# A convolution moved into the first attention's block, and experts' answers summed inside the experts' blocks

## The diff under test

The convolution's stage becomes a class `Filter`, whose steps each engine runs inside the first attention's block. The second group norm is done in two parts, images 0 to 3 (part 1) and 4 to 15 (part 2); `xin` lies in the memory of `probs`, and the filter's banks are those of scores, `keyed` and `out`. The steps of the first attention are started on images 0 to 3, and the rest of the filter is placed among the slots -22, -16 and -10. The experts' stages get an object `following`: after m2 it loads and adds the first pair's answers inside the experts' block, and the second attention loads the second pair's at its start; after m3 it is the whole combine, in which VectorE adds the second answers instead of GpSimd, images are written over the memory of `found`, and two banks and a spare one take the place of eight. `wait_ge(spare_stored)` moves from the load of the router to the storing of pads. The methods of `Filter` that are not shown hold the instructions of the old stage.

```diff
+    def group_stats(self, dve, part):
+        source = self.keep.x1 if part else self.xin
+        mean, _, images = self.of_part[part]   # 0: all of x; 1: images 0 to 3 of x1; 2: images 4 to 15
+        if part == 2:
+            dve.wait_ge(self.rstd_ready, 2)
+        for i in range(IMAGES)[images]:
...
 def attention_stage(...):
+        ahead, rest = (range(-32, -10), range(-10, slots.stop)) if first else (range(0), slots)
                 # sync
-                if answers is not None:
-                    load_answers(0)
+                if first:
+                    filtered.load(sp)
                 if router:
+                    load_answers(1)
                     router.load(sp)
...
                         for q in due(g, -46):
-                            if q > 0:
+                            if q > 1:
                                 load_answers(q)
                 # gpsimd
+                if first:
+                    filtered.set_constants(pool)
+                    filtered.invert(pool, 0)
...
+                    filtered.invert(pool, 1)
                 for g in slots:
+                    if first and g == rest.start:
+                        filtered.invert(pool, 2)
...
                         for q in due(g, -31):
-                            add_answers(q)
+                            if q > 0:
+                                add_answers(q)
                 # vector
                 if first:
+                    filtered.group_stats(dve, 0)
+                    filtered.set_taps(dve)
+                    filtered.filter_rows(dve, 0)
+                    filtered.filter_columns(dve, 0)
+                    filtered.group_stats(dve, 1)
+                    filtered.filter_rows(dve, 2)
                     norm_first_images(0)
                     place_weights()
+                    filtered.filter_columns(dve, 1)
                 else:
+                    stats_in(0, (0, 1))
+                    stats_in(0, (2, 3))
+                    aggregate(0, 0)
                     place_weights()
                     keep_bias()
                 for g in slots:
+                    if first and g == -22:
+                        filtered.filter_columns(dve, 2)
+                    if first and g == -16:
+                        filtered.filter_columns(dve, 3)
+                    if first and g == rest.start:
+                        filtered.group_stats(dve, 2)
                 # scalar
+                if first:
+                    filtered.normalize(act)
+                act.wait_ge(*weights.here)
                 for g in slots:
                 # tensor
                 if first:
+                    pe.wait_ge(filtered.group_ready, 1)
+                    filtered.group_means(pe, 0)
+                    filtered.sum_rows(pe)
+                    filtered.group_means(pe, 1)
                     normed_in(0)
                     images_in(0)
                 pe.wait_ge(w_ready, 1)
                 for g in slots:
+                    if first and g == rest.start:
+                        filtered.group_means(pe, 2)
...
 def run_blocks(...):
                 run_staggered(sp, (0, load))
+                for i in range(sets):
+                    sp.wait_ge(y_stored[i], 16 * turns)
+                following.transfers(sp)
...
+                following.scalar(act)
...
+                following.vector(dve)
...
+                following.tensor(pe)
...
+class FirstAnswers:
+    def transfers(self, sp):
+        self.load(sp, 0)
+    def vector(self, dve):
+        dve.wait_ge(self.found_here, 16)
+        tokens = self.keep.t[:, 0:PAIR_TILES, :]
+        self.nc.vector.tensor_tensor(tokens, tokens, self.found[:], ALU.add).then_inc(self.found_added, 1)
...
+class Combine:
+    def transfers(self, sp):
...
+        for q in range(PAIRS):
+            tiles = self.tiles_of(q)
+            sp.dma_start(self.found[:, tiles, :, :].rearrange("p i k c -> p (i k) c"),
+                         source[:, tiles.start * K:tiles.stop * K, :]).then_inc(self.loaded[q], 16)
+        target = self.out.rearrange("b c h w -> c b (h w)")
+        for q in range(PAIRS):
+            sp.wait_ge(self.copied[q], 1 if q < PAIRS - 1 else 2)
+            sp.dma_start(target[:, 2 * q:2 * q + 2, :], self.images_of(q))\
+                .then_inc(self.stored, 16)
+    def scalar(self, act):
...
+        for q in range(PAIRS):
+            weigh_second(q)
+            if q > 0:
+                copy_images(q - 1, 2)
+        copy_images(PAIRS - 1, 1)
+    def vector(self, dve):
+        for q in range(PAIRS):
+            tiles = self.tiles_of(q)
+            dve.wait_ge(self.loaded[q], 16)
+            for i in range(tiles.start, tiles.stop):
+                last = nc.vector.scalar_tensor_tensor(t[:, i, :], found[:, i, 0, :], weight[:, 0, i:i + 1], t[:, i, :],
+                                                      ALU.mult, ALU.add)
+            last.then_inc(self.first_added, 1)
+            dve.wait_ge(self.second_weighted, q + 1)
+            dve.wait_ge(self.first_added, q + 1)
+            nc.vector.tensor_tensor(t[:, tiles, :], t[:, tiles, :], found[:, tiles, 1, :], ALU.add)\
+                .then_inc(self.t_added, 1)
```

More of the change, by code:

```diff
@@ L35 @@
 PEAK_ROW = 2
+ROWS_BY_PE = (1, 3)
 class Memory:
@@ L364, in __init__, with attention_stage @@
         self.here = (signals.sem(f"{name}_w_here"), 16 * len(self.loads))
-def attention_stage(nc, keep, name, weights, causal, router=None, answers=None):
+def attention_stage(nc, keep, name, weights, causal, router=None, answers=None, image=None, taps=None, layers=None):
     first = weights.norms is not None
-    CHUNKS = 3
+    BLOCKS = 3
     SPAN = 2 * HEADS
@@ L385, in attention_stage @@
     LEAD = 14
-    width = CHUNKS * P if causal else BANK
+    width = BLOCKS * P if causal else BANK
     with ExitStack() as ctx:
@@ L407, in attention_stage @@
         else:
-            found = sb("found", [P, PAIR_TILES, P])
-            found_here, found_added = sem("found_here"), sem("found_added")
+            found, found_here, found_added = answers.found, answers.found_here, answers.found_added
             bias_vT = sb("bias_vT", [P, P])
@@ L432, in attention_stage @@
         out_bank = [mem.bank(f"{name}_out{i}") for i in range(2)]
+        if first:
+            filtered = Filter(nc, mem, keep, image, taps, layers,
+                              probs[:].rearrange("p h n -> p (h n)").rearrange("p (i n) -> p i n", n=PIXELS),
+                              out_bank[1], score_bank + keyed_bank)
         w_ready, w_turned = sem("w_ready"), sem("w_turned")
@@ L490, in load_answers @@
                         sp.wait_ge(found_added, q)
-                    sp.dma_start(found[:], answers.rearrange("(i p) c -> p i c", p=P)[
-                        :, q * PAIR_TILES:(q + 1) * PAIR_TILES, :]).then_inc(found_here, 16)
+                    answers.load(sp, q)
                 def spread(q, p):
@@ L552, in norm_images @@
                     pool.wait_ge(xin_ready, q)
+                    pool.wait_ge(filtered.x1_ready, q // 2 + 1)
                     for p in range(2):
@@ L661, in norm_first_images @@
                         dve.wait_ge(xin_ready, q)
+                    else:
+                        dve.wait_ge(filtered.rstd_ready, 2)
                     for p in range(2):
@@ L725, in peaks @@
                     if causal:
-                        to, chunks = chunk_peak[:, p, h, :], CHUNKS
+                        to, chunks = chunk_peak[:, p, h, :], BLOCKS
                     else:
@@ L788, in _ @@
                     for q in due(g, -25 if first else -29):
-                        stats_in(q, (0, 1))
+                        if first or q > 0:
+                            stats_in(q, (0, 1))
                         if first and q == 0:
@@ L792, in _ @@
                     for q in due(g, -24 if first else -28):
-                        stats_in(q, (2, 3))
+                        if first or q > 0:
+                            stats_in(q, (2, 3))
                     for q in due(g, -23 if first else -26):
-                        aggregate(0, q)
+                        if first or q > 0:
+                            aggregate(0, q)
                     for j in range(PAIR_TILES):
@@ L874, in exp @@
                 def exp(n):
+                    if first and n == 0:
+                        act.wait_ge(filtered.x1_ready, IMAGES // CHUNK)
                     if n % 4 == 0 and n >= HEADS:
@@ L984, in images_in @@
                 def images_in(q):
+                    pe.wait_ge(filtered.x1_ready, q // 2 + 1)
                     if q > 0:
@@ L1140, in _ @@
                 for g in slots:
+                    if first and g == rest.start:
+                        filtered.group_means(pe, 2)
+                        pe.wait_ge(filtered.rows_copied, len(ROWS_BY_PE))
+                        pe.wait_ge(filtered.var_copied, 3)
                     if 0 <= g < SLOTS:
@@ L2067, in run_blocks @@
```

(111 more changed lines are left out.)

480 lines of the change are left out of this document (192 added, 288 removed).

## The program it belongs to

```python
x = x + _L0_conv_ref(_gn(x), f1)          # 32 groups; 3x3 filter f1 (x) f1, one for every channel
x = x + _L1_conv_ref(_gn(x), ...)         # layer norm, 8-head attention in each image, layer norm, out, + normed
t = _to_tokens(x)                         # 4096 tokens x 128
t = t + _L2_attn_ref(_ln_t(t), ...)       # linear attention
t = t + _L2_ffn_ref(_ln_t(t), ...)        # 8 experts, 1 to a token, 512 hidden, gelu
t = t + _L3_attn_ref(_ln_t(t), ...)       # causal attention in each image's 256 tokens
t = t + _L3_ffn_ref(_ln_t(t), ...)        # 16 experts, 2 to a token, 256 hidden, silu gate
return _from_tokens(t, x)
```

## Where the time went without the edit

| | |
|---|---|
| median of 3 runs | 944.56 us (942.99 to 945.9) |
| profiled execution | 943.63 us, span 941.9 us |
| PE, DVE, ACT, POOL busy | 74%, 57%, 53%, 43% of the span |
| granted TensorE clock, mean | 0.862 |
| granted clock, 40 to 60 us | 0.50 |
| granted clock, 100 to 120 us | 1.00 |
| granted clock, 910 to 942 us | 0.50 |
| PE busy, 40 to 60 us | 3.19 us |
| PE busy, 900 to 910 us | 0.00 us |
| PE busy, 440 to 480 us | 40.00 us |
| conv's last instruction, first of the block after it | 52.41 + 2.90, 56.37 us |
| m2's last answer store issued, next block's first instruction | 497.26, 504.65 us |
| combine's first load issued | 911.92 us |

### Its profile

One profiled execution on the slowest core, in us unless ns is written; L12 is line 12 of the kernel. 1 busy time (PEld: TensorE's weight loads), 2 busy tenths in 40 slices (PEclk: granted clock), 3 DMA queues, 4 the chain that ended last, 5 costly groups with the idle time before them and its releaser, 6 DMA issues. The chain is left out here.

```text
span 941.9 us, 19389 instructions
## 1 busy us (share of the span) xinstructions
PE 696.3 (74%) x5479; PEld 582.3 (62%) x5480; DVE 537.9 (57%) x1815; ACT 499.7 (53%) x1087; POOL 404.0 (43%) x527
## 2 busy tenths in 40 slices
PE   0437999998658877439992499999998308999913
PEld 0125667766446666439991388877786208999912
DVE  4947788887335687415552577777774313444416
ACT  2622666777535656327660155655566207788814
POOL 3035444430022555415663220155435534888824
PEclk9858999999957789559996799999999558999965
DMA  4006333442062000022214554555532132333227
GB/s 142 0 9 165 103 93 93 109 105 66 2 178 48 20 18 21 24 60 78 67 45 68 152 156 139 140 158 149 150 104 67 37 67 78 96 91 92 74 81 205
DMA packets 111944, 83.61 MB, mean 89 GB/s; under 512 B 23168, under 2 KB 106240, under 8 KB 111872
## 3 DMA queue, kind: packets, MB, share of 16 engines
q1 hardware_dynamic: 103232, 67.72, 27.5%
q0 software_dynamic: 6912, 14.22, 4.6%
q10 hardware_dynamic: 1728, 0.79, 0.4%
HBM read 28.61 MB, written 19.47 MB: 51 GB/s over the span
## 5 line engine op out<-in xcount | busy, mean ns | idle before, releaser
L878 ACT ACTIVATE a_probs<-a_keyed 128x512 f32<-128x512 f32 (+1 forms) x256 | 137.5, 542 | 115.3 <-PE a_keyed L1057 113.5
L2159 POOL DMA_INDIRECT m_y_rows<-m_b_y_now,m_b_answer_at x120 | 117.3, 978 | 58.8 <-issue 46.9
L1037 PE MATMUL a_score<-k_split,q_split 128*128 128x256 f32 (+1 forms) x512 | 137.3, 352 | 5.9 <-DMA k_split<-a_k_low 3.7
L2239 PE MATMUL m_b_h<-m_b_xT,m_b_w_now 128*128 128x128 f32 x960 | 130.6, 280 | 1.1 <-ACT m_b_w_now L2185 1.0
L2239 PEld LDWEIGHTS m_b_h<-m_b_xT,m_b_w_now 128*128 128x128 f32 x960 | 120.1, 197 | 2.1 <-issue 2.0
L1057 PE MATMUL a_keyed<-q_split,k_split 128*128 128x256 f32 (+1 forms) x512 | 112.0, 302 | 0.5 <-ACT a_probs L878 0.5
L1812 POOL DMA_INDIRECT m_x_rows<-m_r_rows,m_r_row_to x96 | 94.2, 981 | 41.2 <-issue 22.4
L1037 PEld LDWEIGHTS a_score<-k_split,q_split 128*128 128x128 f32 x512 | 88.2, 197 | 32.0 <-issue 21.1
L729 DVE TENSOR_REDUCE a_peak<-a_score 128x2 f32<-128x512 f32 x128 | 86.2, 684 | 20.1 <-PE a_score L1037 19.7
L729 DVE TENSOR_REDUCE a_chunk_peak<-a_score 128x3 f32<-128x384 f32 x128 | 70.7, 554 | 40.2 <-PE a_score L1037 39.1
L2247 PE MATMUL m_b_y<-m_w_down,m_b_hidT 128*128 x640 | 91.0, 275 | 0.4 <-DVE m_b_y_now L2213 0.3
(11 more groups left out here) (282 smaller groups left out, 1440.2 us busy)
## 6 DMA issues: line engine op xcount, KB each, us to landing
q_split<-a_q_high SPq DMA_DIRECT2D x64, 128.0 KB, 2.4
k_split<-a_k_high SPq DMA_DIRECT2D x64, 128.0 KB, 2.5
q_split<-a_q_low SPq DMA_DIRECT2D x64, 128.0 KB, 2.5
k_split<-a_k_low SPq DMA_DIRECT2D x64, 128.0 KB, 2.4
m_b_x_now<-m_x_rows SPq DMA_DIRECT2D x120, 64.5 KB
m_found<-m_y_rows SPq DMA_DIRECT2D x8, 512.0 KB
xin<-in_x SPq DMA_DIRECT2D x4, 512.0 KB
m_w_in<-in_L_ffn_W SPq DMA_DIRECT2D x1, 2048.0 KB
```

The lines of the kernel that those rows point to most:

```text
L878: nc.scalar.activation(probs[:, n % HEADS, 0:width], keyed_bank[n % 2][:, 0:width], ACT.Exp, scale=DH ** -0.5).then_inc(probs_ready, 1)
L1037: last = nc.tensor.matmul(bank[:, start:stop], split[0][:, buffer, h, tile * P:(tile + 1) * P], split[1][:, buffer, h, 0:keys], start=not ...
L2159: pool.indirect_dma_start(out=y_rows, out_offset=bass.IndirectOffsetOnAxis(ap=answer_at[i][:], axis=0), in_=y_now[i][:], in_offset=None)\
L2239: last = nc.tensor.matmul(bank_h[i % 2][:, cols], w_now[i % STAGED][:, cols], xT[i][:], start=True, stop=True)
```

## Expected

Three stretches between full stages, all on the path to the end, were taken to bound the kernel where the change acts: 944.6 less 9 (start), 3 (middle) and 10 (tail) gives about 922 us, range 913 to 932.

## On the chip

Run time went down by 2.5%.

The changed kernel takes 920.86 us (median of 4 runs, 916.58 to 922.23) where the kernel before takes 943.79 us (median of 4 runs beside it): ratio 0.9751, interval 0.9723 to 0.9779. The prediction was 922 us in a range of 913 to 932. The profiled execution took 916.58 us, with a span of 914.8 us; it is the fastest of the four, so the two traces lie 27.1 us apart and the medians 23.

The account below looks back on a forecast made before the run.

Parts of the forecast that it names:

- the tail: Last answer's store to the end: combine's loads start near 904.7 instead of 911.92, and sums are shorter; together 10 us off.
- the middle: Second attention's start, to its first score: about 7 us lost there, the block before ending about 4 later; net 3 off.
- the start: First attention's start: first steps lie among the filter's, so the first score comes at 65 to 68 us; 9 us off.
- the price taken off: Border before the second attention: load and sum of first answers make the block's end later by about 4 us.
- ScalarE, busy with clearing until 50 us: First attention's start: ScalarE can't turn tokens before 50 us, spreads follow some 10 later; first score at 65 to 68.
- The strongest way to the other side: At the start, filter steps delay first steps, late norm stops scores some 25 us; about 947 us whole; slower 0.03.

## Afterwards

### Why the prediction was right, and where it was wrong

The time was forecast as 922 us and is 920.86, and 23 us less than before were forecast as 22. All three places gave time, but each term was missed by about 3 us or more: the tail and the middle gave more than forecast (12.8 us for 10, and 6.3 for 3), the start less (3.5 for 9). These three, from the traces, add up to 22.6 us. That the sum came within 1 us of the forecast is luck: the misses offset each other.

**The main cause: the tail.** The largest part of the gain is that the loads of the combine no longer wait for the end of the experts' block. The first load follows the last store of an answer by 2.3 us in place of 10.5, which is 8.2 us. With the new combine put in a block of its own and nothing else changed, the kernel took 927.94 us, 7.1 more, and the 10.5 us were back. The prediction put 7 us on this, from the store's landing 2.2 us after its issue, and 3 more on the sum and the stores. Those gave 4.6, and no run tells the two apart: a pair's sum fell from 2.06 us to 1.85 to 1.9, and stores begin 7.9 us before the last sum ends (900.69 and 908.57). The tail as a whole gave 12.8 us in the traces where 10 were forecast.

**The middle: 3 us forecast, 6.3 found. The step that failed is that the load and the sum ahead of the block's end would make it later by 4 us.** It became later by 0.1 us (7.5 us after the last store in place of 7.4). The load and the sum run while GpSimd is on its way out of the block: in both kernels its next instruction comes 6.5 us after the end of its last store's issue. With the load and sum put back into the attention the block began no earlier, 7.4 us after the last store, and the first score came 4.5 us later. That kernel's time was not told apart from the changed kernel's, though: 920.5 us beside 920.86, with runs from 918.48 to 924.91, so what the earlier load is worth in the whole isn't shown. The other part is SyncE: with its wait for the spare rows put back, the first score came 2.3 us later and the kernel took 922.97 us, 2.1 more, with an interval that overlaps the changed kernel's. The prediction saw both, and 7 us for them together was close to the 6.4 found between the block's start and the first score; the mistake was the price taken off. The rows of the kernel before had it: the last store lands 2.2 us after its issue, and the block ends 5 us after that, while the other engines have nothing left to do.

A second thing makes the order of issue count. With the first answers' load put back into the attention, the second answers' load stood behind the stores to the spare rows, and 9 us went by from its issue to its sum (499.22 to 508.25), where such a load of 256 KB lands after 3.1 us in the median. In the kernel before, SyncE waited 7.9 us for these stores themselves: 1 MB of zero rows, which landed 7.6 us after its issue, and one number to each row, which landed after 9.2. Most of the 4.5 us above are this, 2.6 by the trace, and the other 1.9 are the first answers' load and sum. The Trainium skill says in "DMA: Bandwidth & Descriptors", section "Two DMAs through the same engine are not ordered", that within one queue of one DMA engine descriptors start in order. By that rule the load can start only when the descriptors of both stores have; the trace agrees, with 9 us from issue to sum.

**The start: 9 us forecast; the first score came 7.4 us earlier, and 3.5 us of it reached the first exponential.** The forecast took the first score for the measure of the stage. It came at 68.6 us, just past the forecast of 65 to 68. But slots 0 to 13 only fill the pipeline, and among them stand the second pair's norm, transposes and keys. On VectorE and TensorE these stand behind the late part of the group norm (images 4 to 15), which ends there at 66.9, so that the second pair's transposes move only from 71.18 to 67.00, 4.2 us, and all behind them by about as much. They don't need that part: the second pair is images 2 and 3, whose group norm was applied at 45.33. Before, the second pair's norm ran while the first score waited for its DMA; now the first score itself stands behind the late norm, some 4 us after its own DMAs were in (by the 1.9 us from the end of the last issue to the score in two other traces, an estimate). With the 4.0 us of late statistics left out, the kernel's first exponential came another 3.05 us earlier; its time, 919.91 us, isn't told apart from 920.86. So the term was mis-sized by taking the wrong event: the order on VectorE and TensorE, with the late norm ahead of the second pair, is what sets the stage. No run has the late norm behind the second pair's steps.

**Also wrong: that ScalarE, busy with clearing until 50 us, would set the first score as well.** With the clearing moved to the very start, first score and first exponential stayed where they were, to 0.01 us (the kernel took 924.07 us, with the linear attention 6.0 us longer in its trace, and an interval that overlaps the changed kernel's).

Alone, the convolution's part made the kernel 6.3 us faster (937.7 beside 944.02, interval 4.3 to 9.1 us), while its trace shows 3.75 us at the end of the first attention. In seven traces of kernels with the changed start, the linear attention began from 3.4 us earlier to 0.5 us later than in the one trace before, 2.6 us earlier in the middle one. So how much of the start's gain reaches the kernel's end isn't settled. In single traces the linear attention takes 140 to 146 us with the same code, at granted clocks of 0.80 to 0.74, and whether the changed start tends to bring the better clock can't be told from one trace a kernel. Of the 27.1 us between the two profiled executions, 6.5 are this stage at 0.80 in place of 0.74, which goes the way of their lying further apart than the medians, 23.

The strongest way to the other side was that steps hold up one another at the start and that the late norm stops the scores for 25 us. It happened in small: about 4 of the 7.4 us by which the first score was earlier didn't reach the first exponential, not more.

### What to carry to other kernels

At the border of two blocks look for the engine that comes out last, and for how long the others have been done: work put ahead of the border on those others can run for nothing up to that length, as 3.4 us of load and sum did here (490.56 to 493.99 in the changed kernel), and a transfer that needs only one semaphore need not wait for the border at all. Price an earlier start by the first step that runs at the stage's steady pace, not by the first instruction of its kind, and look for steps that stand behind work they don't need. And where the granted clock moves a stage by more than a part of the change is worth, read each part from its own stretch.

### What was not expected of the hardware

- The end of a block took long wherever GpSimd had issued indirect DMAs in it. In the changed kernel the next instruction came 7.5 us after the issue of the last one in the first experts' stage (40 stores of answers), in the kernel before 10.5 in the second (80 stores). In the changed kernel it was 9.5 us from the last one of the linear attention (32 indirect stores) to the next stage's first load of tokens (394.69 to 404.21), and 13 behind the second attention (64 of them, 748.63 to 761.58), where stores of pads end too. Behind the first attention, which has none, the linear attention's block began 1.5 us after VectorE's last instruction. Leaving out the last four stores left 8.1 us behind the last answer's copy in the second experts' stage. That it is GpSimd is inferred, since the other engines' work had ended long before. What it does there, and what makes it 8 us in the second stage and 5 in the first, counted from a landing 2.2 us after the issue, no run shows.
- VectorE's steps of the filter take 1.28 us alone, and nearly 2.2 while GpSimd adds, whose sums take 2.1 in place of 1.27. In the changed kernel:

```profile
49.62 1.29 DVE L276 SCALAR_TENSOR_TENSOR x<-hpad,ftaps,x 128x1024 f32<-128x1024 f32 x1
...
53.54 2.18 DVE L274 SCALAR_TENSOR_TENSOR x<-hpad,ftaps,x 128x1024 f32<-128x1024 f32 x1
...
54.78 2.06 POOL L586 TENSOR_TENSOR t<-t,a_residual 128x512 f32<-128x512 f32 x1
55.75 2.17 DVE L276 SCALAR_TENSOR_TENSOR x<-hpad,ftaps,x 128x1024 f32<-128x1024 f32 x1
...
73.64 1.27 POOL L586 TENSOR_TENSOR t<-t,a_residual 128x512 f32<-128x512 f32 x1
```

  The Trainium skill says in "SBUF — State Buffer", section "SBUF: two separate sides", that a VectorE instruction with two SBUF inputs and a GpSimd instruction that reads SBUF take one port pair in turn, each for its whole length, and that the other one waits. The trace agrees in kind: both kinds of instruction grow by 0.8 to 0.9 us where they meet. Taken strictly in turn, a step of 1.28 us and a sum of 1.27 would need 2.55 us a pair, and the trace has one of each every 2.2, so they overlap in part. It is also a cost of mixing the two stages: before, GpSimd had nothing to do beside the filter's steps.
